# Graph attention on one core: the order of half steps and row-sum transposes at a block end

### What does this kernel compute?

```python
def _L0_gnn_ref(node, adj, W, a):
    h = node @ W
    s1 = h @ a[:Fdim, 0]
    s2 = h @ a[Fdim:, 0]
    e = leaky_relu(s1[:, None] + s2[None, :], negative_slope=0.01)
    e = where(adj > 0, e, NEG_INF)
    att = softmax(e, axis=1)
    return h + att @ node

h = maximum(layernorm(x), 0.0)
return x + _L0_gnn_ref(h, adj, W, a)      # x 8192x256 f32, adj 8192x8192 int32
```

### What was edited?

After the last step of a block TensorE now begins with step 0 of the next block on banks 0 and 1, for which it waits for two emptied banks. Then it waits for all four and turns the row sums. Four steps instead of three are begun on banks 0 and 1, and their halves on banks 2 and 3 follow. `LATE` is 4 instead of 3; the tests in ScalarE's and VectorE's programs are rewritten so that they name the same steps as before (ScalarE scales in step 3, VectorE takes the denominators in step 3 and scales in step 4).

```diff
--- before.py
+++ after.py
@@ -38,7 +38,7 @@
     Q = T // U
     HS = 4
     LS = 4
-    LATE = 3
+    LATE = 4
     NP = T // 2
     assert TB == 8 and G * F == IB and PG == 2 and NI >= 3 and Q >= 3 and NB % 2 == 0 and NB >= 4 and NACC == 4
 
@@ -528,7 +528,7 @@
                         copy_sums(b - 1)
                     if k == 2 and not first:
                         take_out(b - 1)
-                    if k == LATE and not first:
+                    if k == LATE - 1 and not first:
                         scale_out(b - 1, 0)
                         scale_out(b - 1, 1)
                 with act.Fori(1, Q - 1) as q:
@@ -772,7 +772,7 @@
                         first_masked()
                     else:
                         masked(n, k, k, 16 * (b * Q + 1))
-                    if k == LATE + 1 and not first:
+                    if k == LATE and not first:
                         dve.wait_ge(denom_ready, 2 * b)
                         scale_out(b - 1, 0)
                     if k > 0:
@@ -782,9 +782,9 @@
                             add_to_sum(n - 1, k - 1)
                     elif not first:
                         add_to_sum(n - 1, U - 1)
+                    if k == LATE - 1 and not first:
+                        denominators(b - 1, NACC // 2)
                     if k == LATE and not first:
-                        denominators(b - 1, NACC // 2)
-                    if k == LATE + 1 and not first:
                         scale_out(b - 1, 1)
                 with dve.Fori(1, Q) as q:
                     for k in range(U):
@@ -1034,20 +1034,21 @@
 
             def later_block(b, last=False):
 
-                pe.wait_ge(acc_free, (b - 1) * NACC + 3)
+                pe.wait_ge(acc_free, (b - 1) * NACC + 2)
+                step(b, 0, now)
+                pe.wait_ge(acc_free, b * NACC)
                 turn_sums(b - 1, 0, NACC // 2)
-                pe.wait_ge(acc_free, b * NACC)
                 turn_sums(b - 1, 1, NACC // 2 + 1)
-                step(b, 0, now)
+                step(b, 1, now)
 
                 pe.wait_ge(sums_taken, 2 * b)
                 turn_out(0, NACC // 2)
-                step(b, 1, now)
+                step(b, 2, now)
 
                 pe.wait_ge(scaled, (b - 1) * (TB // 2) + TB // 4)
                 pe.wait_ge(scaled_too, (b - 1) * (TB // 2) + TB // 4)
                 turn_out(1, NACC // 2)
-                step(b, 2, now)
+                step(b, 3, now)
                 pe.wait_ge(scaled, b * (TB // 2))
                 pe.wait_ge(scaled_too, b * (TB // 2))
                 for jt in range(LATE):
```

### What does the profiler show before the change?

One profiled execution on the slowest core, in us unless ns is written; L12 is line 12 of the kernel. 1 busy time (PEld: TensorE's weight loads), 2 busy tenths in 40 slices (PEclk: granted clock), 3 DMA queues, 4 the chain that ended last, 5 costly groups with the idle time before them and its releaser, 6 DMA issues.

```text
span 1523.0 us, 25414 instructions
## 1 busy us (share of the span) xinstructions
PE 1497.3 (98%) x6741; PEld 1238.7 (81%) x6741; DVE 1394.1 (92%) x1940; ACT 1348.4 (89%) x1738; POOL 1281.2 (84%) x546
## 2 busy tenths in 40 slices
PE   6999999999999999999999999999999999999998
PEld 5878888888888888888888888888888888888886
DVE  7879999999989999899999999899998999899995
ACT  7979889988889888998899888898889988998884
POOL 2579888898879888798888988798887988889885
PEclk9999999999999999999999999999999999999999
DMA  9886555765557555575556555575555755565552
GB/s 313 279 281 211 199 194 192 206 212 194 193 189 213 192 194 193 181 240 194 190 194 204 199 193 193 201 210 192 192 194 182 235 193 193 193 194 194 194 193 82
DMA packets 105848, 307.79 MB, mean 202 GB/s; under 512 B 5184, under 2 KB 39232, under 8 KB 105808
## 3 DMA queue, kind: packets, MB, share of 16 engines
q1 hardware_dynamic: 98496, 299.91, 57.6%
q0 software_dynamic: 7312, 7.37, 3.2%
HBM read 282.07 MB, written 25.20 MB: 202 GB/s over the span
## 4 chain that ended last, share of the span: by engine, by line
PE 91%; ACT 4%; DMA 2%; issue 1%; DVE 1%; SPq 0%; POOL 0%; DVEq 0%; ACTq 0%
PE psum L975 29%; PE psum L969 29%; PE psum L971 29%; PE psum L927 2%; ACT psum L464 1%; DMA x_sb<-x 1%; ACT p_hi L486 1%; PE psum L1019 1%; ACT acc L504 1%; DMA x_plus_hw<-ring 1%; PE psum L1009 1%; PE psum L917 1%; ACT sums_sb L493 0%; DVE ring L728 0%; DVE ring L817 0%
## 5 line engine op out<-in xcount | busy, mean ns | idle before, releaser
L358 POOL TENSOR_TENSOR p_lo<-ring,p_hi 128x1024 fp32r<-128x1024 f32 x512 | 1234.2, 2472 | 171.9 <-ACT p_hi L486 169.3
L969 PE MATMUL psum<-p_hi,node_hi 128*128 128x512 f32 x2048 | 800.0, 391 | 1.6 <-ACT p_hi L479 1.6
L971 PE MATMUL psum<-p_hi,node_lo 128*128 128x512 f32 x2048 | 797.8, 390 | 0.0
L728 DVE SCALAR_TENSOR_TENSOR ring<-psum,f,ring 128x512 f32<-128x512 f32 x1022 | 720.4, 745 | 72.8 <-ACT psum L464 67.6
L464 ACT ACTIVATE psum<-r_buf,neg_f,f 128x512 f32<-128x512 f32 x1022 | 751.9, 766 | 0.3 <-issue 0.2
L486 ACT ACTIVATE p_hi<-ring 128x1024 fp32r<-128x1024 f32 x511 | 541.5, 1060 | 119.9 <-PE psum L975 119.3
L745 DVE TENSOR_TENSOR psum<-psum,ring 128x1024 f32<-128x1024 f32 x504 | 615.2, 1221 | 0.1
L975 PE MATMUL psum<-p_lo,node_hi 128*128 128x512 f32 x2048 | 555.9, 390 | 0.1
L969 PEld LDWEIGHTS psum<-p_hi,node_hi 128*128 128x128 f32 x2048 | 385.1, 188 | 81.4 <-issue 1.8
L975 PEld LDWEIGHTS psum<-p_lo,node_hi 128*128 128x128 f32 x2048 | 384.7, 188 | 81.2 <-POOL p_lo L358 1.1
L971 PEld LDWEIGHTS psum<-p_hi,node_lo 128*128 128x128 f32 x2048 | 385.1, 188 | 79.0
(11 more groups left out here) (79 smaller groups left out, 238.0 us busy)
## 6 DMA issues: line engine op xcount, KB each, us to landing
ring<-adj_t SPq DMA_DIRECT2D x256, 1024.0 KB, 4.8
out<-ring SPq DMA_DIRECT2D x18, 512.0 KB, 3.0
x_sb<-x SPq DMA_DIRECT2D x16, 512.0 KB, 6.1
x_plus_hw<-ring SPq DMA_DIRECT2D x16, 512.0 KB, 4.1
out<-acc POOLq DMA_DIRECT2D x7, 1024.0 KB, 14.0
r_buf<-r_rows SPq DMA_DIRECT2D x7, 512.0 KB, 5.5
ring<-x_plus_hw SPq DMA_DIRECT2D x1, 1024.0 KB, 5.2
wx<-w SPq DMA_DIRECT2D x1, 256.0 KB, 3.7
```

The costliest lines, as they stand in the source:

```text
L358: nc.gpsimd.tensor_tensor(p_lo[:, k % LS, :], ring_f[:, k, :], p_hi[:, k % HS, :].bitcast(F32), ALU.subtract).then_inc(p_lo_ready, 1)
L728: nc.vector.scalar_tensor_tensor(out=ring_f[:, k, columns], in0=psum[:, W0 + half, :], scalar=f1[:, bass.ts(jt, 1)], in1=ring[:, k, column ...
L969: nc.tensor.matmul(psum[:, bank, :], node_hi[:, jt, features(bank)], p_hi[:, jt % HS, columns(bank)], start=(jt == 0), stop=False)
L971: nc.tensor.matmul(psum[:, bank, :], node_lo[:, jt, features(bank)], p_hi[:, jt % HS, columns(bank)], start=False, stop=False)
```

### How long did it take before?

| | us |
|---|---|
| median of 3 runs | 1524.58 (1524.43 to 1526.03) |
| the profiled execution: its own time | 1524.75 |
| its span | 1523.0 |
| TensorE matmul busy | 1497.3 (98%) |
| VectorE busy | 1394.1 (92%) |
| ScalarE busy | 1348.4 (89%) |
| GpSimd busy | 1281.2 (84%) |
| granted TensorE clock, mean | 0.996 of full speed |

### What was predicted before the run?

TensorE was taken to bound the kernel, with 91% of the chain; 0.47 us saved less about 0.2 us leaves 0.27 us, times seven 1.9 us, slightly more at the last block end: 1522.4 us, range 1521.1 to 1524.2.

### What happened to the run time?

Change in run time: +1.5%.

The kernel became slower: 1547.62 us (1545.85 to 1548.53, 4 runs) against 1524.51 us before (4 runs), a ratio of 1.0149 with a 95% interval of 1.0138 to 1.0161. That is 23.1 us, or 3.3 us for each of the seven block ends.

A forecast was written before the change was run, and what follows sets the result against it.

The forecast's parts named there:

- the two waits vanish: At seven block ends, TensorE's waits for bank 2 (0.28 us) and bank 3 (0.19 us) go: 0.47 us each block end.
- a new wait of about 0.2 us ahead of the second output transposes: At each block end TensorE waits about 0.2 us for VectorE's later scaling, leaving 0.27 us of the gain.
- VectorE's chain moves back and keeps its length: From sum transposes' start to VectorE's last first-half scaling stays 4.61 us, starting 1.1 us later at each block end.
- the way to the slower side: Step 4's weights come later than their reserve; TensorE waits about 0.5 us each block end, 1528 us; slower had 0.07.

### Why was the prediction wrong?

The forecast for the changed kernel was 1522.4 us, with 1521.1 to 1524.2 as the range; it took 1547.62 us, against 1524.51 us before.

**The main cause.** Turning the row sums behind a half step moved VectorE's denominators about 1.0 us back. Their first instruction, a minimum of two 128x8 tensors, came from 0.94 us ahead of GpSimd's subtraction (the 128x1024 low part of the weights of step 3) to 0.09 us behind it. GpSimd had begun first, and the minimum lasted about 2.3 us instead of 0.17 us at each of seven block ends, until GpSimd was done. With GpSimd made to start after the denominators, and nothing else altered, the changed kernel took 1521.92 us instead of 1547.62. With a collision put into the kernel before, by moving the minimum under the subtraction while the order on TensorE stayed, the minimum took 1.69 us and the kernel 1535.14 us instead of 1524.29. The hold is therefore enough to slow the kernel, and without it the change doesn't slow it.

The Trainium skill, SBUF — State Buffer, section "Who interferes with whom", states that a VectorE instruction with two SBUF inputs contends with a GpSimd instruction that reads SBUF, and that the second to start is blocked until the first is done. By that rule the trace agrees: the minimum began at 273.35 under a subtraction from 273.26 to 275.65, and ended at 275.67. The same section says that some VectorE instructions with one SBUF input can be caught too, `tensor_scalar` among them. This was also seen: with the minimum moved away, the maximum behind it (a `tensor_scalar` from SBUF to SBUF) took 2.32 us instead of 0.16, and the kernel stayed slow with 1546.52 us.

**How 2.1 us of hold became 3.7 us.** The changed kernel against the one with GpSimd held back differs by 25.7 us, 3.67 us for each block end. The first block end in the two traces shows where. From the last low products to the second group of output transposes TensorE needs 2.79 us against 0.64 (2.15 more, which is the hold); the eight transposes take 1.14 us against 0.82 (0.32 more); the half step behind them 2.71 us against 1.47 (1.24 more). That makes 3.71 us.

The last two terms, 1.56 us, are the clock: the granted clock was 0.57 of full speed over these 4 us, 1.2 GHz for most of them, after TensorE had been idle for 2.17 us. With the minimum moved behind the last scaling and the maximum held in its place, TensorE was idle for 2.06 to 2.10 us at the block ends; the clock fell at six of the seven and stayed at 1.00 at one, and from that block end to the next are 179.10 us instead of 180.63 to 180.91. That is about the same 1.6 us. In the kernel before with the collision put in, TensorE was idle for 1.43 us, the clock stayed at 1.00, and the block end cost 1.55 us. The falls thus followed the long idle times, though not each of them; no run changed the clock by itself, and why it stayed up once is open.

**Right: the two waits vanish.** Before, TensorE waited for ScalarE to empty banks 2 and 3, once ahead of the sum transposes and once among them; the prediction put this at 0.47 us for each block end and let it vanish behind the half step. In the changed kernel the half step follows 0.22 us after the last matmul, and the sum transposes take 1.04 us instead of 1.22.

**Right, once the hold is gone: a new wait of about 0.2 us ahead of the second output transposes.** It was forecast because VectorE's chain moves back with the row sums. With GpSimd held back it measured 0.18 us, and that kernel took 1521.92 us where 1522.4 was forecast for the change: 1.1 to 3.8 us less than the kernel before by its interval, where 2.2 was forecast. Every term of the sum held but the length of VectorE's chain. As forecast for the change itself the wait missed: it was 2.17 us.

**Wrong: that VectorE's chain moves back and keeps its length.** This is the step that failed. The prediction carried over 4.61 us from the start of the sum transposes to VectorE's last scaling of the first half. In the changed kernel the same chain runs from 271.40 to 278.10, 6.70 us, and the 2.1 us more lie in the minimum. With GpSimd held back it runs from 271.07 to 275.63, 4.56 us. The prediction shifted one engine's instructions in time and did not look at what runs on the neighbour at the new time. The rows were in the trace of the kernel before: GpSimd's subtraction started at 273.88, and the minimum at 272.94, which with the forecast shift of 1.1 us is 274.04.

**Wrong: the way to the slower side.** The prediction saw one way for the kernel to become slower: weights of step 4 that come too late, at 0.5 us for each block end and 1528 us in all. Those weights came in time even in the changed kernel, at its first block end: GpSimd's part of step 4 began at 284.89, step 4 began on TensorE at 287.57 with no wait, and its low products at 289.38. With four half steps begun on banks 0 and 1 but the row sums still turned first, the kernel took 1524.33 us, the time of the kernel before.

### What carries over to other kernels?

When a change moves a chain of short instructions on VectorE, lay its new times over GpSimd's rows as well as over TensorE's: here a short chain that began 0.09 us behind GpSimd cost 25.7 us. The whole chain has to be clear of the subtraction, for the maximum behind the minimum was held as well when it came first. Here an instruction whose shape was unchanged and whose duration grew from 0.17 to 2.3 us was held, and the row that ended 0.02 us before it named the holder. Where both engines must meet, it can be cheaper to hold back the one with reserve (GpSimd, which after its delayed subtraction was still idle for 4.7 us) than to move work on the one that TensorE waits for.

### What was not expected of the hardware?

A hold is booked as busy time of the held instruction: VectorE's busy time is 1405.2 us in the changed kernel and 1390.5 us with GpSimd held back, for the same work. The 14.7 us between them are seven times 2.1 us of hold.

Masked weights and scalings, which read PSUM, were not lengthened under the same subtraction. In the run with GpSimd held back, the two masked instructions from 273.43 took 1.41 us together while the subtraction ran from 273.74 to 276.12, as long as the 1.41 us at 275.91 in the changed kernel, when GpSimd was idle. The two scalings from 274.76 took 0.87 us under the subtraction, as long as those at 277.23 in the changed kernel.
